# A decoder layer's attention on TensorE: second scores and weighted sums issued in pairs of chunks, two transposes moved

### What does this kernel compute?

```python
qkv = relu(x @ qkv_weight.T)                       # linear attention, 32 heads of 8
vk = einsum('bnhe,bnhd->bhed', v_pad, k); vk_q = einsum('bhed,bnhd->bnhe', vk, q)
x = layernorm(x + (vk_q[..., :D] / (vk_q[..., D:] + EPS)) @ proj_weight.T + proj_bias)

q, k, v = x @ Wq.T, ctx @ Wk.T, ctx @ Wv.T         # cross attention, 16 heads of 16
q, k = rope2d(q, itok), rope2d(k, itok)
attn = softmax(einsum('bhqd,bhkd->bhqk', q, k) * scale)
x = layernorm(x + einsum('bhqk,bhkd->bhqd', attn, v) @ Wo.T + bo)

P = x @ U1; H = gelu(P @ V1 + b1)                  # feed-forward, rank 64, hidden 1024
x = layernorm(x + (H @ U2) @ V2 + b2)
```

### What does the change do?

Only the order of instructions on TensorE and ScalarE changes. From chunk 2 on, two chunks of second scores are issued back to back, then two weighted sums. The projection `proj1` still stands between the weighted sum of chunk 1 and the scores of chunk 4. The transpose `x2_t` of the sequence before, which stood ahead of the scores of chunk 7, now comes behind the weighted sum of chunk 5, directly ahead of `p_ff`. The transpose `x1_t` moves from ahead of the last weighted sum to behind it, and ScalarE copies the weighted sums (`ev_pv`) ahead of the transposed first norm (`ev_x1`).

```diff
@@ ScalarE, step @@
                 if tail:
                     ev_p(b - 1)
+                ev_pv(b)
                 if linear:
                     ev_x1(b + 2)
-                ev_pv(b)
@@ TensorE, step @@
-                for j in range(2, NQ):
+                for j in range(2, NQ, 2):
                     scores2(b, j, par)
+                    scores2(b, j + 1, par)
                     pv(b, j - 2, par, cross)
-                    if j == 3 and linear:
+                    pv(b, j - 1, par, cross)
+                    if j == 2 and linear:
                         proj1(m, 0)
                         proj1(m, 1)
                     if j == 6 and tail:
                         x2_t(p, linear, cross)
                 if tail:
                     p_ff(p)
                 pv(b, NQ - 2, par, cross)
+                pv(b, NQ - 1, par, cross)
                 if linear:
                     x1_t(m)
-                pv(b, NQ - 1, par, cross)
```

### Where does the old version spend its time?

The page is one execution under the profiler, slowest core; times in us unless marked ns, Lnnn a source line. Parts: engine busy times, 40 slices in busy tenths (PEclk is TensorE's granted clock), DMA queues, the critical chain, the costliest instruction groups (busy, mean ns, idle before and its releaser), DMA issues.

```text
span 634.6 us, 12941 instructions
## 1 busy us (share of the span) xinstructions
PE 585.9 (92%) x4352; PEld 401.6 (63%) x4352; DVE 457.3 (72%) x975; ACT 302.2 (48%) x439; POOL 283.8 (45%) x300
## 2 busy tenths in 40 slices
PE   1775999999999999999999999999998969999993
PEld 1764667676767767686868585868674625455561
DVE  5468588888888879797888888888878672244434
ACT  5221445454546363727273635454444526656561
POOL 4745335453636364544545454546443301224334
PEclk9988899999999999999999999999999888999998
DMA  7415100202020101011110102010100000033322
GB/s 266 109 55 153 59 2 10 68 10 68 7 69 13 62 21 54 20 55 46 30 64 11 67 8 66 8 66 8 34 9 18 26 1 18 17 106 119 107 99 100
DMA packets 26031, 33.80 MB, mean 53 GB/s; under 512 B 6552, under 2 KB 12440, under 8 KB 26008
## 3 DMA queue, kind: packets, MB, share of 16 engines
q1 hardware_dynamic: 25240, 33.07, 16.3%
q10 hardware_dynamic: 768, 0.43, 0.3%
HBM read 22.73 MB, written 8.65 MB: 49 GB/s over the span
## 4 chain that ended last, share of the span: by engine, by line
PE 77%; issue 8%; DVE 7%; POOL 4%; ACT 2%; DMA 1%; POOLq 0%; SPq 0%; DVEq 0%; ACTq 0%
PE FR L1001 16%; PE BK L1001 15%; PE BK L1164 11%; PE SC L1147 10%; PE SC L1121 8%; PE FR L1077 4%; PE FR L1069 3%; PE FR L1205 3%; DVE nmax L848 3%; PE FR L1059 3%; PE BK L1175 2%; POOL rs L533 2%; POOL c_fm L538 2%; PE BK L1077 1%; PE SC L1133 1%
## 5 line engine op out<-in xcount | busy, mean ns | idle before, releaser
L848 DVE TENSOR_REDUCE nmax<-SC 128x4 f32<-128x1024 f32 x128 | 150.8, 1217 | 14.1 <-PE SC L1121 14.1
L625 ACT ACTIVATE probs<-SC 128x1024 f32<-128x1024 f32 x128 | 129.3, 1025 | 34.2 <-PE SC L1147 31.0
L1121 PE MATMUL SC<-k_blk,q_grp 96*128 96x512 f16 x256 | 77.0, 394 | 5.5 <-DVE nmax L848 5.5
L1164 PE MATMUL BK<-probs,v_aug 128*32 128x256 f32 x1024 | 81.2, 391 | 0.0
L1147 PE MATMUL SC<-q_grp,k_blk 128*128 128x256 f16 x512 | 75.7, 276 | 0.5 <-ACT probs L625 0.5
L1147 PEld LDWEIGHTS SC<-q_grp,k_blk 128*128 128x128 f16 x512 | 43.7, 99 | 27.2 <-issue 20.2
L439 POOL TENSOR_TENSOR att_fm_l<-att_raw,att_fm_h 128x512 fp32r<-128x512 f32 x16 | 20.5, 1284 | 76.7 <-ACT att_raw L606 76.7
L428 POOL TENSOR_TENSOR k_cos<-k,cos_t 128x512 f16<-128x512 f16 x16 | 18.4, 1152 | 78.3 <-ACT k L587 77.8
L686 ACT ACTIVATE probs<-SC,b_ff 128x512 f32<-128x512 f32 x64 | 39.6, 688 | 24.4 <-PE SC L1326 23.7
L829 DVE TENSOR_SCALAR x_tm<-y,mv,rs 128x256 f32<-128x256 f32 x32 | 39.2, 1265 | 0.8 <-POOL rs L444 0.8
L1164 PEld LDWEIGHTS BK<-probs,v_aug 128*32 128x32 f32 x1024 | 20.4, 108 | 28.8 <-issue 19.4
(11 more groups left out here) (174 smaller groups left out, 1600.6 us busy)
## 6 DMA issues: line engine op xcount, KB each, us to landing
x_fm<-in_x_fm SPq DMA_DIRECT2D x16, 256.0 KB, 2.7
x_tm<-in_x_tm SPq DMA_DIRECT2D x16, 256.0 KB, 2.9
c_fm<-in_c_fm SPq DMA_DIRECT2D x16, 256.0 KB, 3.4
k_blk<-k_rope SPq DMA_DIRECT2D x256, 8.0 KB, 1.8
x_kept<-x2b SPq DMA_DIRECT2D x16, 256.0 KB, 2.1
x_tm<-x_kept SPq DMA_DIRECT2D x16, 256.0 KB, 2.7
out<-c_fm SPq DMA_DIRECT2D x16, 256.0 KB, 2.0
cos_t<-rope_tables SPq DMA_DIRECT2D x1, 896.0 KB
```

The source lines that it names most:

```text
L625: act.activation(probs[:, j % 4], SC[j % 2][:], ACT.Exp, scale=SCALE).then_inc(s_exp, 1)
L848: dve.tensor_reduce(nmax[:, t, HC * q:HC * q + HC], SC[c % 2][:], AX.X, ALU.max, negate=True).then_inc(s_max, 1)
L1121: mm = pe.matmul(SC[c % 2][:, k:k + 2].rearrange("p h t -> p (h t)"), q_grp[par][0:QR, hd // HG, t * P:(t + 1) * P], k_blk[par][0:QR, hd:h ...
L1164: mm = pe.matmul(BK[q // 2][HP * k:HP * (k + 1), (q % 2) * T:(q % 2 + 1) * T], v_aug[par][:, t, HC * q + k], probs[:, j % 4, k], start=(t ...
```

### How fast was the old version?

| what | before |
|---|---|
| median of 3 runs | 636.39 us (632.85 to 638.66) |
| span of the profiled execution | 634.6 us |
| PE busy | 585.9 us, 92% of the span |
| DVE busy | 457.3 us, 72% |
| ACT busy | 302.2 us, 48% |
| POOL busy | 283.8 us, 45% |
| chain that ended last | PE 77%, issue 8%, DVE 7%, POOL 4%, ACT 2%, DMA 1% |
| exponential of one chunk, L625 | 128 times, mean 1025 ns |
| row maximum of one chunk, L848 | 128 times, mean 1217 ns |
| second scores, matmuls of L1147 | 512, busy 75.7 us |
| weighted sums, matmuls of L1164 | 1024 records, busy 81.2 us |

### What was expected?

The prediction took TensorE to bound the kernel where the change acts. A gain of about 0.9 us a step against losses of 1.1 made +0.2, over 15 steps +3 us: 639 us, range 632 to 648.

### What happened to the run time?

Run time went up by 1.2%.

| | before | after |
|---|---|---|
| median | 634.62 us (631.56 to 638.66) | 642.05 us (641.09 to 645.17) |
| span of the profiled execution | 634.6 us | 640.2 us |
| PE busy | 585.9 us, 92% | 575.7 us, 90% |
| chain that ended last | PE 77%, issue 8%, DVE 7%, ACT 2% | PE 64%, issue 12%, DVE 10%, ACT 8% |
| one step in the loop | 30.52 us | 30.90 us |

The ratio is 1.0118, 95% interval 1.0073 to 1.0164: 1.2% slower. The step is the mean of 11 steps, between the starts of ScalarE's copies of the values (L580): 131.31 to 467.04 us before, 131.54 to 471.44 after. After, every step of the loop takes 30.90 us; before, steps of about 30.47 and 30.57 us take turns, and the mean of each trace resolves more than the medians do.

What follows compares the result with a forecast made beforehand.

Steps and rivals of the forecast that it cites:

- TensorE bounds the kernel, so only gaps and entries count: Where the change acts, the chain lies wholly on TensorE, a step repeats every 30.6 us, and no work is removed.
- The clock was to stay: Whole kernel: the clock should not change, since TensorE stays as busy.
- Pairing saves about 0.9 us a step of entries of one kind of work after another: Scores and weighted sums on TensorE: two or three entries into scores and four into weighted sums drop, about 0.9 us a step.
- The entry of 0.13 us: Weighted sum on TensorE: its 0.57 us holds some 0.13 of entry, as four score matmuls move alike numbers of columns.
- p_ff waits about 0.7 us for ScalarE's copy: Ahead of p_ff: x2_t stands directly before it, its copy takes 0.60 us, and TensorE waits about 0.7 with the handover.
- Chunk 7 waits about 0.2 us for the exponential of chunk 5: Second scores: a TensorE pair takes about 1.95 us, its exponentials 2.17; with two PSUM tiles chunk 7 waits about 0.2.
- The row maximum comes late and the third chunk of first scores waits about 0.2 us: First scores: VectorE's subtraction and row maximum start some 0.7 us later; the keys' product hides most, leaving about 0.2.
- The sum: Whole kernel: gain and losses together give +0.2 us a step, over 15 steps +3 us, 639 us.
- the outcome that was given most weight, within 1%: Whole kernel: time within 1% of before, chance 0.62; slower by over 1% had 0.30, faster by over 1% 0.08.

### Why the prediction came out right, and which of its terms were off

The main cause, outright: **x2_t, the transpose whose copy by ScalarE the next product p_ff needs, now stands directly ahead of p_ff, and TensorE waits for the copy in each of 15 steps.** With this transpose alone put back between the two chunks of scores the changed kernel took 625.42 us instead of 642.05, and a step 29.78 us instead of 30.90. With it alone moved in the kernel before, the kernel took 647.69 us, and a step 31.38 instead of 30.52.

| kernel | one step, us | against before |
|---|---|---|
| before | 30.52 | |
| pairs alone | 29.76 | -0.76 |
| x1_t alone moved | 30.56 | +0.04 |
| x2_t alone moved, no pairs | 31.38 | +0.86 |
| pairs and x1_t moved | 29.78 | -0.74 |
| pairs and x2_t moved | 30.88 | +0.36 |
| all three (after) | 30.90 | +0.38 |

(In the kernels "pairs alone" and "pairs and x1_t moved" x2_t stands between two chunks of scores; before, it stood behind a weighted sum.)

Point by point, each with what the prediction said in brief:

- *TensorE bounds the kernel, so only gaps and entries count: held.* Before, it was busy for all 30.55 us of a step. After, its matmuls take 0.65 us less, and it is idle for 1.00 us. The clock was to stay, and did (0.972 before, 0.973 after), though TensorE is less busy (90% of the span against 92%).
- *Pairing saves about 0.9 us a step of entries of one kind of work after another: held in size.* In the chain two weighted sums side by side take 1.00 us and one takes 0.57, which leaves 0.14 for the entry where 0.13 was estimated. A chunk of scores behind weighted sums takes 0.54 us, behind other work 0.44. The changed order has four entries into weighted sums less, two into second scores, and the first scores stand behind a transpose: 4 x 0.14 + 2 x 0.10 + 0.10 = 0.86 us. With the pairs alone a step gained 0.76 us: three entries into weighted sums 0.42, two into scores 0.20, and 0.15 because x2_t takes 0.44 behind scores and 0.59 behind a weighted sum.
- *The entry of 0.13 us was estimated from equal numbers of columns in four score matmuls and a weighted sum: the number came out in part by luck.* The trace records eight matmuls of 256 columns for a weighted sum and four for a chunk of scores, and the eight of p_ff, as wide and also in f32, take 1.01 us where a weighted sum without its entry takes 0.43. The columns don't give the base time.
- *p_ff waits about 0.7 us for ScalarE's copy: held*, 0.69 us of idle time. With the lost overlap of 0.07 it costs 0.76.
- *Chunk 7 waits about 0.2 us for the exponential of chunk 5: the wait came, 0.22 us, but its working was wrong.* From the end of the weighted sums of chunks 2 and 3 (356.09 + 0.89 + 1.00 = 357.98) to the start of those of chunks 4 and 5 (359.18) after takes 1.20 us, of which scores are 0.54 + 0.44. The prediction took 2.17 us for two exponentials from a line of 3.25 us for three. In that line each waits for scores that come every 0.54 + 0.57 us; one exponential takes 1.02. After, those of chunks 4 and 5 took 1.95 us together (356.58 to 358.53), no more than the time that the prediction gave TensorE's pair. The wait comes of the start: the exponential of chunk 4 can't begin before the scores of chunk 4 are done. So the mechanism, two PSUM tiles and an exponential that TensorE waits for, is right, and the size is luck. The wait isn't a cost of the pairs as such either: with x2_t between the two chunks of scores its 0.44 us covers it.
- *The row maximum comes late and the third chunk of first scores waits about 0.2 us: the wait came and was undersized.* VectorE's subtraction starts 0.83 us after the first scores, where it started 0.16 after them, as forecast (0.7 later). TensorE is idle for 0.26 us, and with the lost overlap of 0.15 the wait costs 0.41. It is nearly paid for: the last two weighted sums stand side by side, the first scores stand behind a transpose, and two waits for ScalarE shrink: that of the keys' product for the copy of the weighted sums (0.03), and that of the transposes of the attention output for the copy of the keys (they take 0.88 us instead of 0.96 to 1.04; that it is this wait is read from the program's semaphores). With x1_t alone moved a step took 0.04 us more and the kernel 637.18 us, ratio 1.0014 (0.9986 to 1.0042).
- *The sum was +0.2 us a step and 639 us; the traces have +0.38, or 5.7 us in 15 steps, and the median is 642.05 us.* The time lies in the predicted range, but the outcome that was given most weight, within 1%, was narrowly missed (1.2% slower, ratio 1.0118). Added up from the pieces above, the gain is 0.86 us and the losses 0.76 + 0.22 + 0.41, less 0.03 and about 0.12 for the two waits that shrink, which gives +0.38. So the gain was 0.04 less than forecast and the losses 1.24 against 1.1. The term that was most off is the wait for the row maximum, and what all the wait terms lacked is the same: a group of matmuls that has to wait also loses its overlap with the group before.

The move of x2_t costs more in pairs (1.12 us a step) than without them (0.86) because it is then measured against its better place between two chunks of scores: 0.69 + 0.07 us ahead of p_ff, 0.22 ahead of chunk 7's scores, and 0.60 instead of 0.44 for x2_t itself, which is 1.14.

Could the same place have lost its time through more changes of kind rather than through the wait? With one weighted sum put between x2_t and p_ff, which adds a change of kind, a step fell from 30.90 to 30.49 us and the kernel took 637.66 us. The weighted sum runs in the wait. So it is the wait.

The entries go with the shape of the weights in the trace: the weighted sums load 128*32 and write their 32 columns to a quarter of the partitions; their neighbours load 128*128, the first scores 96*128 and p_ff 128*64. The weight loads, which elsewhere run ahead of the matmuls, stand idle for 0.21 us ahead of a weighted sum and for 0.41 behind it, and not at all between a transpose and scores (kernel before):

```profile
356.07 0.16 PEld L1164 LDWEIGHTS BK<-probs,v_aug 128*32 128x32 f32 x8 [0.21 <-issue]
356.64 0.42 PEld L1077 LDWEIGHTS FR<-ident,x_tm 128*128 128x128 f32 x4 [0.41 <-issue]
357.03 0.42 PEld L1147 LDWEIGHTS SC<-q_grp,k_blk 128*128 128x128 f16 x4
```

The Trainium skill, TensorEngine Tiling (Array Packing), Key Properties, says: "Changing tiling mode (not just tile) drains the TensorE". The trace agrees as far as it goes: 0.14 us into a weighted sum, 0.10 out of it into scores and 0.15 into a transpose, and nothing to be seen between transposes, projections and scores, though these differ in type (f32 and f16). How the 0.24 of one trip in and out into scores is shared between its ends depends on where the profile puts the ends of matmuls. No run here changes the shape of the weighted sums' weights alone, so that it is the mode is argued, not shown.

### What carries over to other kernels?

A gain from grouping like work can be real and still be lost to what the grouping pushes together: here the pairs, with x2_t between two chunks of scores, were worth 0.76 us a step, and the same transpose put directly ahead of its consumer cost 1.12. When an order on a busy engine is changed, list each producer and consumer that pass through another engine and see how much work is left between them; ahead of p_ff it had been 1.01 us, for a copy of 0.60, and became none. A short piece of work whose result must go around another engine can be put where this engine would wait anyway, as x2_t between the two chunks of scores, and with enough other work behind it to cover the copy (there a chunk of scores and two weighted sums). To price a wait, compare the starts of the groups around it with the starts where nothing waits, and not the idle time alone.

### What did the runs show of the hardware that was not expected?

A group of f32 transposes (four of 128 columns) takes 0.44 us behind f16 scores and 0.59 to 0.60 behind a weighted sum, so in the chain leaving the weighted sums costs a transpose 0.15 us and scores only 0.10.

A wait of TensorE on another engine costs more than the idle time that the timeline shows. The eight matmuls of p_ff last 1.08 us in the timelines of the kernels before and after, and 1.01 us pass from their start to the start of the weighted sum behind them in both (358.24 to 359.25 before, 361.46 to 362.47 after). Without a wait they begin 0.07 us ahead of the end of the group before; a chunk of scores begins about 0.16 us ahead of it. After a wait this overlap is gone. For the scores of chunk 7 after, the idle time is 0.05 us and the delay 0.22.
